# Transposes over the whole TensorE array in place of products with the identity in column tiles, in the loop of a decoder layer

**Trace summary.** How to read it: one execution, slowest core, us unless ns; L and a number is a source line. 1 busy time by engine, 2 the same in 40 slices (tenths; PEclk the granted TensorE clock), 3 DMA queues, 4 the chain that set the end, 5 groups by cost and what they waited for, 6 DMA issues and landing times.

```text
span 311.9 us, 10378 instructions
## 1 busy us (share of the span) xinstructions
PE 250.3 (80%) x4101; PEld 164.8 (53%) x4102; DVE 171.9 (55%) x527; ACT 169.8 (54%) x250; POOL 119.9 (38%) x162
## 2 busy tenths in 40 slices
PE   1547469969999999999999998997630699999950
PEld 1334326526666757656657654534320377787840
DVE  0245514426786786786675766615546057677660
ACT  1202027757787778777877877896310144444520
POOL 9025115015027228137236245110212017676773
PEclk9958659999999999999999999999955699999996
DMA  6001998864935946947828529430360223200000
GB/s 199 17 17 54 135 328 299 207 150 140 160 112 170 149 129 173 147 144 162 160 85 184 133 78 193 82 120 2 97 134 23 53 61 88 52 19 25 25 18 6
DMA packets 32980, 35.31 MB, mean 113 GB/s; under 512 B 3857, under 2 KB 29204, under 8 KB 32800
## 3 DMA queue, kind: packets, MB, share of 16 engines
q1 hardware_dynamic: 29792, 30.82, 41.8%
q0 software_dynamic: 1248, 2.14, 2.7%
q10 hardware_dynamic: 1888, 1.64, 1.8%
HBM read 17.13 MB, written 9.52 MB: 85 GB/s over the span
## 4 chain that ended last, share of the span: by engine, by line
PE 54%; issue 13%; DMA 10%; POOL 10%; DVE 6%; SPq 3%; ACT 3%; POOLq 0%; DVEq 0%; ACTq 0%
PE psO L358 16%; PE psS L358 15%; PE psX L358 10%; PE psY L358 10%; POOL out L1291 7%; DMA slots<-x2s,slot 2%; ACT p L509 2%; DMA oT<-outputs_and_sums 2%; DMA outputs_and_sums<-oS 2%; DMA xTb<-xT 2%; SPq L340 2%; DMA qst<-q_parts 1%; SPq L347 1%; DVE rden L671 1%; PE psG L1186 1%
## 5 line engine op out<-in xcount | busy, mean ns | idle before, releaser
L509 ACT ACTIVATE p<-psS 128x1024 f32<-128x1024 f32 x128 | 127.1, 1024 | 49.1 <-PE psS L358 48.2
L358 PE MATMUL psS<-qst,kst 128*32 128x512 bf16 x1024 | 80.1, 383 | 5.8 <-DMA qst<-q_parts 3.0
L358 PE MATMUL psO<-p,vaug 128*32 128x256 f32 x1024 | 80.3, 382 | 3.0 <-ACT p L509 1.8
L358 PEld LDWEIGHTS psS<-qst,kst 128*32 128x32 bf16 x1024 | 31.5, 97 | 28.8 <-issue 7.1
L358 PEld LDWEIGHTS psO<-p,vaug 128*32 128x32 f32 x1024 | 29.4, 109 | 25.6 <-ACT p L509 13.1
L1291 POOL DMA_INDIRECT out<-y,xs x23 | 23.8, 1037 | 5.1 <-issue 5.1
L770 POOL DMA_INDIRECT slots<-x2s,slot x16 | 16.3, 1018 | 23.6 <-DVE slot L118 20.3
L1156 DVE TENSOR_TENSOR hid<-silu,psU 128x352 f32<-128x352 f32 x23 | 12.0, 521 | 22.2 <-ACT silu L1258 22.2
L1287 POOL TENSOR_TENSOR rstd<-ve,half 128x1 f32<-128x1 f32 x23 | 13.0, 567 | 26.8 <-DVE ve L1173 26.6
L761 POOL TENSOR_TENSOR rstd<-ve,half 128x2 f32<-128x2 f32 x8 | 5.6, 705 | 42.8 <-DVE ve L567 42.8
L1258 ACT ACTIVATE silu<-psG 128x352 f32<-128x352 f32 x23 | 10.7, 464 | 19.6 <-PE psU L1186 19.6
(11 more groups left out here) (150 smaller groups left out, 421.2 us busy)
## 6 DMA issues: line engine op xcount, KB each, us to landing
kst<-ksplit SPq DMA_DIRECT2D x64, 128.0 KB, 4.4
outputs_and_sums<-oS SPq DMA_DIRECT2D x7, 512.0 KB, 2.6
qst<-q_parts SPq DMA_DIRECT2D x32, 96.0 KB
gu<-gate_up SPq DMA_DIRECT2D x1, 2816.0 KB, 11.0
ctxb<-ctxT SPq DMA_DIRECT2D x8, 256.0 KB, 3.5
oT<-outputs_and_sums SPq DMA_DIRECT2D x14, 128.0 KB
q_parts<-qsplit SPq DMA_DIRECT2D x8, 192.0 KB
xs<-slots SPq DMA_DIRECT2D x23, 66.0 KB, 1.8
```

What stands on the lines that cost most here:

```text
L358: return nc.tensor.matmul(out_, l, r, start=start, stop=stop, **k)
L509: nc.scalar.activation(p2[:, c % NP2, :], psS[:, c % 2, :], ACT.Exp, scale=SCALE, bias=-CEILING).then_inc(probs_ready, 1)
```

**Timings so far.**

| what | value |
|---|---|
| time, median of 3 runs | 315.27 us (314.28 to 315.39) |
| time of the profiled execution | 313.69 us |
| span of the profiled execution | 311.9 us |
| TensorE matmuls busy | 250.3 us (80%) |
| TensorE weight loads busy | 164.8 us (53%) |
| VectorE busy | 171.9 us (55%) |
| ScalarE busy | 169.8 us (54%) |
| GpSimd busy | 119.9 us (38%) |
| the loop with scores | about 42 to 222 us of the span |

**Computes.**

```python
x = layernorm(x + self_attention(x))         # one head of 128
x = layernorm(x + cross_attention(x, ctx))   # 16 heads of 8, 512 keys
x = layernorm(x + experts(x))                # 8 experts, hidden 352, each token to one expert
```

**Change tried.** In iterations 0 to 7 `turn` was `turn_columns`: for each block of 128x128 four products with the identity, one for each column tile, each in normal float32 matmul. It is now `nc.tensor.transpose`, one transpose over the whole array, as the iterations outside the scores already had it. The steps `p1T`, `x1T` and `x2T` are the users of `turn`.

```diff
-        def turn_columns(out_, l, ident):
-            return mm_columns(out_, l, ident)
-
         def step(name, i, p):
             beside_scores = 0 <= i < B
             mm = mm_columns if beside_scores else mm_whole
-            turn = turn_columns if beside_scores else nc.tensor.transpose
+            turn = nc.tensor.transpose
             bank = ps[BANK[name]]
```

**Outcome.** The changed kernel takes 318.08 us (median of 20 runs, 315.26 to 328.11) against 315.36 us for the kernel before (20 runs, 311.64 to 317.64). The medians differ by 2.7 us, 0.9%.

What follows compares the result with a forecast made beforehand. TensorE was taken to bound the loop: a saving of 5.4 us against 8.5 us for changes of form, less 0.3 hidden in idle time, gave plus 2.8 us, so 318.0 us, range 311.0 to 321.5.

Steps and rivals of the forecast that it cites:

- TensorE sets the pace in the loop: In the loop: TensorE is busy 31.96 of 32 us at full clock from 96 to 128 us, groups following without a gap.
- time that it gains or loses there goes into the end almost whole: TensorE's gains or losses in the loop reach the total time almost whole; only 192 to 224 us has some 4 us idle.
- The saving: Transposes of p1T, x2T and x1T: a block takes 0.11 us less than its 0.22 us; 50 blocks save 5.4 us.
- The two changes of form: Each of 19 transpose groups switches the array to whole and back: about 0.45 us a group, 8.5 us in all.
- The way to the other side: Array changes form without waiting, the whole 5.4 us comes back, 309.9 us; faster by over 0.5% was given 0.26.

**Why the prediction was right in time and wrong in cause.**

The forecast was 318.0 us, 311.0 to 321.5, slower by over 0.5% as the likeliest; measured are 318.08 us against 315.36 before. The time was met, by luck: the reason given for it was not what made it.

Three names are needed for this. p1T, x1T and x2T are the groups of transposes in the loop, and an iteration is measured from the start of one x2T to the next. y2 is TensorE's product with the attention's output aT. The outputs' trip is what comes before aT: each iteration stores the outputs oS (512 KB) to HBM and loads them back as oT, of which VectorE makes aT.

**TensorE sets the pace in the loop.** Held: in 96 to 128 us it is busy 31.45 of 32 us. But the step "time that it gains or loses there goes into the end almost whole" left out that the stretch has a second chain close beside it, the outputs' trip, which ended 1.6 us ahead of its reader in an undisturbed iteration before (aT ready at 147.11 us, y2 at 148.75).

**The saving: 0.11 us a block, 5.4 us in all.** Held in size. Whole-array transposes start 0.11 us apart in the loop too, apart from the second of each group.

**The two changes of form: 0.45 us a group, 8.5 us in all.** This is the step that failed. A group pays 0.26 us for both, some 0.17 on the way in and 0.09 on the way out, so 19 groups cost about 4.9 us. It was summed from two waits, 0.32 us for the tails of the last products and 0.22 for weights that can't be loaded ahead. The weights indeed are not loaded ahead (the load starts with its product, where it started 0.11 us ahead in column work), but the two waits do not add: 0.26 us is less than the tails alone. Which of them is paid is not shown. Against the saving of 5.4 us nothing is lost: an iteration without other waits takes 22.14 us after and 22.28 before. With the store and the load of the outputs left out of both kernels, the one with whole-array transposes took 311.23 us and the one with column tiles 313.83 us.

**The main cause of the measured loss** is that the stores of the outputs land late, because instruction fetches fall into them. The change takes 112 of 1031 TensorE instructions out of an iteration. The profile's queue q8, called instruction, brings one packet of 16 KB for about every 252 TensorE instructions, which fits blocks of 256, and 1031 is 7 more than four blocks; so before the packets came at nearly the same place in each iteration, 2.4 to 3.3 us behind the store's issue, when nearly all of it was through. With 919 they wander, and some fall into the store. In the seven profiles of kernels that store, 49 stores in all, every one of the 11 with a packet 0.4 to 2.2 us behind its issue landed late, at 4.0 to 5.1 us; of the 15 with one at 2.3 to 2.8 us three did; of the 23 others none, all at 3.4 us or less. A late store makes TensorE wait ahead of y2: 3.8 us in one profile of the changed kernel and 7.0 in another, against 1.9 before. After the longest wait in the profile with 3.8, of 2.92 us, TensorE was also granted 0.57 of its clock for 4 us, and that iteration took 22.41 us instead of 20.11.

These waits don't account for all that two profiles differ by. The profile of the changed kernel with 3.8 us of waits is 5.9 us longer than that of the kernel before: 3.6 us from the first x2T to the last, 2.3 of them in the one iteration just named, 0.6 ahead of the first x2T, and 1.7 behind the last, which no run here explains.

That the loss comes with the trip, and not with the new transposes alone, is shown by leaving the trip out: the same change is then a gain. Without the trip, the kernel with whole-array transposes has a ratio of 0.9855 (0.9798 to 0.9912) to the kernel before, and the one with column tiles 0.9985 (0.9935 to 1.0035). That the fetches' places alone can make such a loss is shown by the kernel before with nothing but 52 idle instructions ahead of its loop: it took 322.6 us against 314.7, a ratio of 1.0274 (1.0137 to 1.0412), of which 0.5 us is its later start, and three of its seven stores were late. The way back is shown less firmly. The changed kernel with 112 idle instructions, put where TensorE waits anyway, had a ratio of 1.0004 (0.9967 to 1.0042) in place of 1.0111 (1.0076 to 1.0146); by medians it still was 1.4 us above the kernel before, in place of 2.7, and two of its stores were late.

**The way to the other side, 309.9 us, "the array changes form without waiting".** It does wait, so that mechanism is not there; yet without the trip the changed kernel comes 2.6 us below its partner. What kept the kernel from a gain was a wait that the forecast did not name.

What stays open: why a packet at 2.3 to 2.8 us, when the store's bulk is through, made three stores of 15 late and not the others; and about 2 us of the gain without the trip. For a packet that comes earlier, the traces show how one of 16 KB holds a store of 512 KB up: in one late store it took 1.8 us, and eight packets of 4 KB, a sixteenth of the store, came one by one behind it, until 4.3 us after the issue, when the rest had been through at 2.3 us. That one DMA engine carried both is an inference. The size of the loss in a single execution is also not fixed: the changed kernel's times spread from 315.26 to 328.11 us.

**What to carry to other kernels.**

Where a DMA that the critical engine will soon need has a slack of one or two us, look at what else can fall into it, instruction fetches included: an edit that only changes the number of instructions moves all fetches behind it. Before putting a loss down to the new instructions, compare an iteration in which nothing waits with the same one before (here 22.14 and 22.28 us), and then list the waits that are not in both. And two equal numbers are no proof: here a forecast of plus 2.7 us met plus 2.7 us for another reason.

**What the runs showed of the hardware.**

- A change from column tiles to the whole array and back under load cost 0.26 us, some 0.17 on the way in and 0.09 on the way out, and the first weights were not loaded ahead; a whole-array float32 transpose of 128x128 costs 0.11 us, the same block in column tiles 0.22 us.
- The queue q8 brought one packet for about every 252 TensorE instructions. A store of 512 KB that takes 2.6 us alone took 4.0 to 5.1 us when such a packet came 0.4 to 2.2 us behind its issue (11 of 11). In one of them a sixteenth of the store came behind the packet, 4 KB every 0.16 us.
- An instruction of TensorE that only waits for a semaphore long since set cost 0.109 us ahead of the first product (96 of them 10.47 us); in the loop, 16 products and weight loads of psS in column tiles go by in 0.43 us, 0.03 us each.
- TensorE's granted clock went to 0.57, mostly the 1.2 GHz level, in the 4 us behind a stretch with 1.08 of 4 us busy; behind one with 2.31 of 4 us it stayed at 2.4 GHz.
